# A Mamba-2 mixer and a mixture of experts in one kernel: BD and the gate logits reordered, and the mixer's last step with state updates first and the second four heads in other banks

## The chip, the core and the metric

One core of a Trainium2 chip runs the whole kernel in one launch. The metric is the device time of an execution in microseconds; the median of the runs is compared. TensorE, VectorE, ScalarE, GpSimd and SyncE run at the same time, each through its own queue in order, and wait for one another on semaphores. In profile rows they are PE (PEld for its weight loads), DVE, ACT, POOL and SP.

## The reference

Input u is 2 sequences of 2048 tokens with 512 channels. Both halves of the layer add to the residual:

```python
x = u + mixer(layernorm(u))
x = x + experts(layernorm(x))
```

The mixer projects each token to a gate z (1024 channels), to xBC (1152 channels: x in 8 heads of 128, B and C of 64 each) and to dt (8 heads). xBC goes through a causal convolution of four taps and a silu. Then the state space recurrence runs over the tokens, here in chunks of 128:

```python
Y_diag = C B^T * exp(segment sums of A dt) @ (x dt)        # inside a chunk
state  = decay * state + B^T decayed to the chunk's end @ (x dt)
Y_off  = C decayed from the chunk's start @ state          # from chunks before
y = rmsnorm((Y_diag + Y_off + D x) * silu(z)) @ W_out
```

The second half is a mixture of 12 experts: a softmax over gate logits of the normed x, the two best experts per token, each with a capacity of 427 places, a gated MLP of width 64, and a weighted add of its rows into the output.

## The kernel before

Two blocks of code follow each other: the function `mixer` and the function `experts`. Only the mixer is touched. It goes over 16 blocks of 256 tokens (Q = 2 tiles of 128), alternating between the two sequences b. Its 17 steps are a software pipeline. Step n does the **front** of block n (projections of xBC and z, convolution, silu, dt), the **back** of block m = n - 1 (the recurrence, the gating, the output projection) and the **end** of block n - 2 (residual, second layernorm, gate logits). Steps 2 to 15 have all three; step 16 has no front. Each engine has its own `step` function with its order written out by hand; TensorE's loop is unrolled.

PSUM's eight banks are named in pairs: TP (transposes, dt, gate logits), IP (projections), LB (segment sums, later the output projection), YB (B transposed, C B^T, states, heads, sums of squares).

What happens in a step, by function:

- TensorE's `b_turn` and `cb` (lines 479 to 490) write B transposed, decay sums and C B^T to YB; `ecs` (523) expands decays to LB; `seg(s)` (503, 504), four of them, makes segment sums of heads in LB; `states(q)` (513) makes the new state of tile q in YB from XD and BD; `heads(four)` (538, 542) makes four heads of Y from M, XD, CD and the states S, SM; `project(g)` (565) the output projection of two heads in three matmuls each; `squares` (550) sums of squares per token; `gate_turn` (458) transposes XN, and `gates` (467) makes the logits. `piece` (384) is one projection of 128 channels, 12 matmuls.
- VectorE's `c_decay` (1088, 1091) makes CD and ECE from LB, `b_decay` (1057) makes BD from YB[0] and ESUF, in two instructions; `cb_mask` (1082); `mix(s)` (1076) makes M from LB and the mask; `carry(q)` (1105) updates the state; `gated(g)` (1112, 1117) reads the heads from YB and multiplies by silu(z); `low_part(g)` (1122) splits off the low part for the output projection; `sums` and `output` (1127, 1135) close block n - 2; `norm2_stats`, `norm2_moments`, `norm2` (899, 906, 908, 886 to 895) are its second layernorm, `logit` (1015) copies its logits. `soft_w` (947) is a step of dt's softplus. `maxima`, `probabilities` and `choice` are the softmax and the choice of experts for the first 14 blocks, done in step 16.
- ScalarE's `suffix` writes ESUF and then ECT (721, 726), `decay(s)` (716) takes the exponential of a seg in place, `norm2` (665) writes XN, `xn_turned` (733) copies the transposed XN to XNT, `high(g)` (739) and `square(g)` (743) serve the output projection, `evac` (688, 696) empties a projection's bank.
- GpSimd's `step` (335) makes the segs' inputs in eight instructions, `squares` (353, 355) adds squares over heads.

XNT lies in the second half of M, so mix(2) waits for gates, and `gates` for XNT. heads(1) writes the same banks as heads(0) and waits for them to be read:

```python
else:
    pe.wait_ge(v_y, n * 4 + 2)
...
out = YB[k][:, g * BT + q * P:g * BT + (q + 1) * P]
```

VectorE's part of a step from c_decay on, before the change:

```python
c_decay, [norm2_stats, norm2_moments], soft_w, [norm1], [norm2],
b_decay, cb_mask, convs(0), mix 0, mix 1, convs(1, 2),
carry 0, [logit], carry 1, mix 2, mix 3, convs(3, 4), gated 0, gated 1
```

Of the kernel before, what the change touches and what calls it, by code (L numbers as in the profile page):

```python
# [23 lines left out]
P = 128  # L24
# [6 lines left out]
BT = 256  # L31
Q = BT // P
BLOCKS = TOK // BT
# [55 lines left out]
def mixer(nc, u, w_in, conv_w, conv_b, dt_b, a_log, d_skip, norm_w, w_out, gate, table, out_d, xn_d, TOP, REV, U):  # L89
# [5 lines left out]
    with ctx:  # L95
# [135 lines left out]
        def known(n):  # L231
            return isinstance(n, int)

        def slot(c):
# [141 lines left out]
        def _(pe):  # L376
# [149 lines left out]
            def heads(n, b, four):  # L526

                if four == 0:
                    pe.wait_ge(v_m, (n + 1) * 4)
                    pe.wait_ge(v_cd, (n + 1) * 2)  # L530
                    pe.wait_ge(v_s, n * 8 + 8)
                else:
                    pe.wait_ge(v_y, n * 4 + 2)
                for g in range(2):
                    for q in range(Q):
                        for k, h in enumerate(pair(2 * four + g)):
                            out = YB[k][:, g * BT + q * P:g * BT + (q + 1) * P]
                            nc.tensor.matmul(out, XD[:, q, h * P:(h + 1) * P], M[:, q, h, :], start=q == 0, stop=False, skip_group_check=True)  # L538
                    for q in range(Q):
                        for k, h in enumerate(pair(2 * four + g)):  # L540
                            out, half = YB[k][:, g * BT + q * P:g * BT + (q + 1) * P], slice(64 * k, 64 * k + 64)
                            mm = nc.tensor.matmul(out, S[b][q][half, h // 2, :], CD[half, h // 2, q * P:(q + 1) * P], start=False, stop=True,  # L542
                                                  skip_group_check=True)
                mm.then_inc(p_y, 1)
# [7 lines left out]

            def project(n, g):

                pe.wait_ge(a_gh, n * 4 + g + 1)
                pe.wait_ge(v_gl, n * 4 + g + 1)
                if g == 0:
                    pe.wait_ge(v_m, n * 4 + 4)
                if known(n) and n == 0 and g == 0:
                    pe.wait_ge(v_wo, HEADS)  # L560
                for q in range(Q):
                    t = slice(q * P, (q + 1) * P)
                    for k, h in enumerate(pair(g)):
                        for i, (x, w) in enumerate(((GH, OL), (GL, OH), (GH, OH))):
                            mm = nc.tensor.matmul(LB[q][:, :], x[g % 2][:, k, t], w[:, h, :], start=g == 0 and k == 0 and i == 0,  # L565
                                                  stop=g == 3 and k == 1 and i == 2)
                mm.then_inc(p_out, 1)

            def step(n, b):
# [30 lines left out]
                if end and front:  # L600
                    gate_turn(n - 2)
                if back:
                    states(m, 1)
                    seg(m, 2)
                    seg(m, 3)
                if end and front:
                    gates(n - 2)
                pieces(6)
# [23 lines left out]
                if end and not front:  # L632
                    gates(n - 2)
                if back:
                    project(m, 3)
                    squares(m, c)

            u_turn(0)
# [6 lines left out]
        def _(act):  # L645
# [120 lines left out]
            def step(n, b):  # L766
# [32 lines left out]
                evacs(4, 5)  # L799
                if not front:  # L800
                    exps(0)
                if back:
                    decay(m, 2)
                    decay(m, 3)
                if end and not front:
                    root(2, n - 2)
                    norm2(n - 2)
# [56 lines left out]
        def _(dve):  # L864
# [243 lines left out]
            def gated(n, b, g):  # L1108

                dve.wait_ge(p_y, n * 2 + g // 2 + 1)  # L1110
                for k, h in enumerate(pair(g)):
                    op = nc.vector.scalar_tensor_tensor(XC[b][:, h, :], XC[b][:, h, :], DSK[:, h:h + 1], YB[k][:, (g % 2) * BT:(g % 2 + 1) * BT],  # L1112
                                                        ALU.mult, ALU.add)
# [33 lines left out]
            def step(n, b):  # L1147
# [19 lines left out]
                if back:  # L1167
                    c_decay(m, c)
                if end and front:
                    norm2_stats(n - 2)  # L1170
                    norm2_moments(n - 2)
# [6 lines left out]
                if back:  # L1178
                    b_decay(m, c)
                    cb_mask(m)  # L1180
# [5 lines left out]
                if back and front:  # L1186
                    carry(m, c, 0)
                if end and front:
                    logit(n - 2, b)
                if back and front:  # L1190
                    carry(m, c, 1)
                if back and front:
                    mix(m, 2)
                    mix(m, 3)
                if not front:
                    maxima(0)
                    norm2_stats(n - 2)
                    norm2_moments(n - 2)
                convs(3, 4)
                if not back:  # L1200
                    norm1_stats(n + 1)
                if not front:
                    mix(m, 2)
                    mix(m, 3)
                    carry(m, c, 0)
                    probabilities(0)
                    carry(m, c, 1)
                if not front:
                    norm2(n - 2)
# [541 lines left out]
```

## Time and profile before

| what | us |
|---|---|
| median of 3 runs | 1231.23 (1230.97 to 1233.42) |
| the profiled execution | 1229.19 |
| its span | 1227.4 |
| TensorE matmuls busy | 1057.8 (86% of the span) |
| VectorE busy | 866.5 (71%) |
| ScalarE busy | 582.4 (47%) |
| GpSimd busy | 373.5 (30%) |

The mixer takes the first 1019 us of the span, the experts the rest. In the page's 40 slices TensorE is at 9 tenths or more in nearly all of the mixer. A busy TensorE is not one at its peak, since its matmuls are pipelined and overlap in the rows; a matmul's cost is better read from one start to the next. The same holds for instructions of the other engines that follow each other closely. The granted clock of TensorE (PEclk) is 1.00 at its full speed and 0.50 at its lower level.

### The profile page before, as it was taken

What the parts mean: (1) busy time and instruction counts of PE and PEld (TensorE: products, weight loads), DVE (VectorE), ACT (ScalarE), POOL (GpSimd) and SP (SyncE); (2) the same over time, 40 slices, a digit from 0 to 9 for tenths busy, and PEclk for the clock granted to TensorE, in tenths of its full rate; (3) what the DMA queues carried; (4) which work ended last, traced back from release to release, by engine and by line L of the source; (5) the groups of instructions that cost most, each with busy time, mean ns of one, the idle gap of its engine ahead of it and who ended that gap; (6) DMA issues with size and microseconds to landing.
All of it is one profiled execution on the core that took longest, in us unless ns stands there. A gap on an engine that the chain in (4) does not pass through costs nothing. (4 is left out here: it accounts for less than half of the span.)

```text
span 1227.4 us, 22206 instructions
## 1 busy us (share of the span) xinstructions
PE 1057.8 (86%) x7476; PEld 937.1 (76%) x7476; DVE 866.5 (71%) x2242; ACT 582.4 (47%) x1325; POOL 373.5 (30%) x322
## 2 busy tenths in 40 slices
PE   5899999999999999999999999999999663598740
PEld 4798888898989898989898989898988553475520
DVE  6886778777877777877777777777776658486520
ACT  5654545454545454545455454545544223285520
POOL 2404040404040404030303030303131214778863
PEclk9899999999999999999999999999999675598875
DMA  7100010100110101010102010202010201499875
GB/s 260 35 1 36 36 35 36 36 36 35 36 49 22 52 18 53 18 59 11 55 17 69 1 70 1 69 1 70 1 53 1 98 34 35 118 222 196 174 97 65
DMA packets 42906, 70.94 MB, mean 58 GB/s; under 512 B 7866, under 2 KB 14778, under 8 KB 42786
## 3 DMA queue, kind: packets, MB, share of 16 engines
q1 hardware_dynamic: 33490, 48.17, 11.6%
q0 software_dynamic: 9312, 21.44, 9.4%
q8 instruction: 58, 0.95, 0.3%
q14 instruction: 46, 0.38, 0.1%
HBM read 42.20 MB, written 28.44 MB: 58 GB/s over the span
## 5 line engine op out<-in xcount | busy, mean ns | idle before, releaser
L384 PE MATMUL bank<-uL,WH 128*128 128x256 f32 x1088 | 325.2, 299 | 6.6 <-ACT XC L696 5.0
L384 PE MATMUL bank<-uH,WL 128*128 128x256 f32 x1088 | 312.2, 287 | 0.0
L384 PE MATMUL bank<-uH,WH 128*128 128x256 f32 x1088 | 311.7, 287 | 0.0
L384 PEld LDWEIGHTS bank<-uL,WH 128*128 128x128 f32 x1088 | 210.4, 193 | 19.7 <-ACT XC L696 5.5
L384 PEld LDWEIGHTS bank<-uH,WL 128*128 128x128 f32 x1088 | 211.1, 194 | 1.4
L384 PEld LDWEIGHTS bank<-uH,WH 128*128 128x128 f32 x1088 | 211.0, 194 | 0.0
L991 DVE SCALAR_TENSOR_TENSOR XC<-RAW,CW,XC 128x256 f32<-128x256 f32 x384 | 171.4, 515 | 0.0
L344 POOL COPY S<-SN 128x512 f32<-128x512 f32 x16 | 12.9, 803 | 452.6 <-PE bank L542 452.6
L688 ACT COPY RAW<-bank 128x256 f32<-128x256 f32 x144 | 54.1, 376 | 146.9 <-PE bank L384 92.3
L353 POOL TENSOR_TENSOR XC<-XC 128x512 f32<-128x512 f32 x48 | 62.0, 1292 | 197.8 <-ACT XC L743 196.2
L565 PE MATMUL bank<-OL,GH 128*128 128x512 f32 x256 | 104.4, 408 | 0.8 <-ACT GH L739 0.8
L565 PE MATMUL bank<-OH,GH 128*128 128x512 f32 x256 | 101.4, 396 | 0.0
L565 PE MATMUL bank<-OH,GL 128*128 128x512 f32 x256 | 101.3, 396 | 0.0
L712 ACT ACTIVATE SZ<-bank 128x256 f32<-128x256 f32 x128 | 44.9, 373 | 102.7 <-PE bank L384 92.9
L1112 DVE SCALAR_TENSOR_TENSOR XC<-XC,DSK,bank 128x256 f32<-128x256 f32 x128 | 55.5, 474 | 41.9 <-PE bank L542 41.9
L1403 POOL DMA_INDIRECT out<-YS,TO x48 | 74.5, 1552 | 30.7 <-issue 17.0
L538 PE MATMUL bank<-M,XD 128*128 128x128 f32 x512 | 74.2, 290 | 7.6 <-DVE SN L1105 5.1
L706 ACT ACTIVATE XC<-XC 128x256 f32<-128x256 f32 x128 | 48.9, 413 | 56.6 <-DVE XC L991 56.4
L538 PEld LDWEIGHTS bank<-M,XD 128*128 128x128 f32 x512 | 65.2, 199 | 12.3 <-issue 6.0
L696 ACT ACTIVATE XC<-bank,CB_,CW 128x256 f32<-128x256 f32 x128 | 73.9, 577 | 0.0
L1122 DVE TENSOR_TENSOR GL<-XC,GH 128x512 fp32r<-128x512 f32 x64 | 45.1, 704 | 36.4 <-ACT GH L739 36.3
L513 PE MATMUL bank<-XD,BD 128*64 128x128 f32 x512 | 37.7, 293 | 31.7 <-DVE BD L1057 31.7
(227 smaller groups left out, 2249.2 us busy)
## 6 DMA issues: line engine op xcount, KB each, us to landing
U<-u SPq DMA_DIRECT2D x16, 512.0 KB, 3.7
X<-u SPq DMA_DIRECT2D x16, 512.0 KB, 3.8
out<-X SPq DMA_DIRECT2D x16, 512.0 KB, 2.8
normed<-XN SPq DMA_DIRECT2D x16, 512.0 KB, 2.8
W<-w SPq DMA_DIRECT2D x12, 256.0 KB, 3.5
W<-w SPq DMA_DIRECT2D x24, 128.0 KB, 4.4
XC<-w_in SPq DMA_DIRECT2D x2, 512.0 KB, 5.8
XD<-w_in SPq DMA_DIRECT2D x2, 512.0 KB, 7.6
```

What stands on the lines that cost most here:

```text
L353: pool.tensor_tensor(XC[b][:, two(0), :], XC[b][:, two(0), :], XC[b][:, two(g), :], ALU.add).then_inc(g_part, 1)
L384: mm = nc.tensor.matmul(out, w[:, c, wcols], x[:, c, ucols], start=k == 0, stop=k == 3 * DC - 1)
L538: nc.tensor.matmul(out, XD[:, q, h * P:(h + 1) * P], M[:, q, h, :], start=q == 0, stop=False, skip_group_check=True)
L565: mm = nc.tensor.matmul(LB[q][:, :], x[g % 2][:, k, t], w[:, h, :], start=g == 0 and k == 0 and i == 0, stop=g == 3 and k == 1 and i == 2)
L688: nc.scalar.copy(RAW[:, slot(c), 3:3 + BT], src).then_inc(a_raw, 1)
L696: nc.scalar.activation(dst, src, ACT.Identity, bias=CB_[:, c:c + 1], scale=CW[:, c, 3:4]).then_inc(a_piece, 1)
L706: nc.scalar.activation(XC[b][:, c - 1, :], XC[b][:, c - 1, :], ACT.Silu).then_inc(a_silu, 1)
L712: nc.scalar.activation(SZ[:, GATE[k], :], IP[(NX + k + 1) % 2][:, 0:BT], ACT.Silu).then_inc(a_piece, 1)
L991: op = nc.vector.scalar_tensor_tensor(dst, RAW[:, slot(c), k:k + BT], CW[:, c, k:k + 1], dst, ALU.mult, ALU.add)
L1112: op = nc.vector.scalar_tensor_tensor(XC[b][:, h, :], XC[b][:, h, :], DSK[:, h:h + 1], YB[k][:, (g % 2) * BT:(g % 2 + 1) * BT], ALU.mult, ...
L1122: nc.vector.tensor_tensor(GL[g % 2][:, :, :], XC[b][:, two(g), :], GH[g % 2][:, :, :].bitcast(F32), ALU.subtract).then_inc(v_gl, 1)
L1403: pool.indirect_dma_start(out_d, bass.IndirectOffsetOnAxis(ap=TO[r][0:WIDTH[q], q:q + 1], axis=0), YS[r][0:WIDTH[q], q, :], None, compute_ ...
```

## The change

On TensorE, in steps with front, back and end, `gates(n - 2)` moves from behind `seg(2)` and `seg(3)` to ahead of them, still behind `states(1)`. In the last step `states(1)` moves behind the two segs, heads(1) writes to the banks IP instead of YB and waits for the projections' last reader instead of `gated`, and `squares` goes between the two halves of `project(3)`. ScalarE's `exps(0)` in the last step moves behind two decays.

On VectorE, `b_decay` moves up to stand right behind `c_decay` in every step, and `logit` moves from between the two carries to behind `convs(3, 4)`. In the last step `carry(0)`, `mix(2)`, `mix(3)` and `carry(1)` come first, and the softmax of the first 14 blocks and the second norm of block 14 follow. `gated` reads heads 4 to 7 of the last block from IP. No instruction is added or removed.

```diff
--- before.py
+++ after.py
@@ -231,6 +231,12 @@
         def known(n):
             return isinstance(n, int)
 
+        def last(n):
+            return known(n) and n == BLOCKS - 1
+
+        def yb(n, four):
+            return IP if last(n) and four else YB
+
         def slot(c):
             return (c - 1) % RING
 
@@ -529,16 +535,19 @@
                     pe.wait_ge(v_m, (n + 1) * 4)
                     pe.wait_ge(v_cd, (n + 1) * 2)
                     pe.wait_ge(v_s, n * 8 + 8)
+                elif last(n):
+                    pe.wait_ge(a_piece, BLOCKS * NC)
                 else:
                     pe.wait_ge(v_y, n * 4 + 2)
+                Y = yb(n, four)
                 for g in range(2):
                     for q in range(Q):
                         for k, h in enumerate(pair(2 * four + g)):
-                            out = YB[k][:, g * BT + q * P:g * BT + (q + 1) * P]
+                            out = Y[k][:, g * BT + q * P:g * BT + (q + 1) * P]
                             nc.tensor.matmul(out, XD[:, q, h * P:(h + 1) * P], M[:, q, h, :], start=q == 0, stop=False, skip_group_check=True)
                     for q in range(Q):
                         for k, h in enumerate(pair(2 * four + g)):
-                            out, half = YB[k][:, g * BT + q * P:g * BT + (q + 1) * P], slice(64 * k, 64 * k + 64)
+                            out, half = Y[k][:, g * BT + q * P:g * BT + (q + 1) * P], slice(64 * k, 64 * k + 64)
                             mm = nc.tensor.matmul(out, S[b][q][half, h // 2, :], CD[half, h // 2, q * P:(q + 1) * P], start=False, stop=True,
                                                   skip_group_check=True)
                 mm.then_inc(p_y, 1)
@@ -550,7 +559,7 @@
                     mm = nc.tensor.matmul(YB[0][:, q:q + 1], XC[b][:, pair(0)[0], q * P:(q + 1) * P], ones, start=True, stop=True)
                 mm.then_inc(p_ss, 1)
 
-            def project(n, g):
+            def project(n, g, parts_of=range(Q)):
 
                 pe.wait_ge(a_gh, n * 4 + g + 1)
                 pe.wait_ge(v_gl, n * 4 + g + 1)
@@ -558,13 +567,14 @@
                     pe.wait_ge(v_m, n * 4 + 4)
                 if known(n) and n == 0 and g == 0:
                     pe.wait_ge(v_wo, HEADS)
-                for q in range(Q):
+                for q in parts_of:
                     t = slice(q * P, (q + 1) * P)
                     for k, h in enumerate(pair(g)):
                         for i, (x, w) in enumerate(((GH, OL), (GL, OH), (GH, OH))):
                             mm = nc.tensor.matmul(LB[q][:, :], x[g % 2][:, k, t], w[:, h, :], start=g == 0 and k == 0 and i == 0,
                                                   stop=g == 3 and k == 1 and i == 2)
-                mm.then_inc(p_out, 1)
+                if q == Q - 1:
+                    mm.then_inc(p_out, 1)
 
             def step(n, b):
                 front, back, end, more = parts(n, b)
@@ -599,12 +609,15 @@
                 pieces(5)
                 if end and front:
                     gate_turn(n - 2)
-                if back:
+                if back and front:
                     states(m, 1)
+                if end and front:
+                    gates(n - 2)
+                if back:
                     seg(m, 2)
                     seg(m, 3)
-                if end and front:
-                    gates(n - 2)
+                if not front:
+                    states(m, 1)
                 pieces(6)
                 pieces(7, 8)
                 if back:
@@ -631,9 +644,13 @@
                     project(m, 2)
                 if end and not front:
                     gates(n - 2)
-                if back:
+                if back and front:
                     project(m, 3)
                     squares(m, c)
+                if not front:
+                    project(m, 3, (0,))
+                    squares(m, c)
+                    project(m, 3, (1,))
 
             u_turn(0)
             for n in range(BLOCKS + 1):
@@ -797,11 +814,11 @@
                 if end and front:
                     xn_turned(n - 2)
                 evacs(4, 5)
+                if back:
+                    decay(m, 2)
+                    decay(m, 3)
                 if not front:
                     exps(0)
-                if back:
-                    decay(m, 2)
-                    decay(m, 3)
                 if end and not front:
                     root(2, n - 2)
                     norm2(n - 2)
@@ -1109,7 +1126,8 @@
 
                 dve.wait_ge(p_y, n * 2 + g // 2 + 1)
                 for k, h in enumerate(pair(g)):
-                    op = nc.vector.scalar_tensor_tensor(XC[b][:, h, :], XC[b][:, h, :], DSK[:, h:h + 1], YB[k][:, (g % 2) * BT:(g % 2 + 1) * BT],
+                    op = nc.vector.scalar_tensor_tensor(XC[b][:, h, :], XC[b][:, h, :], DSK[:, h:h + 1],
+                                                        yb(n, g // 2)[k][:, (g % 2) * BT:(g % 2 + 1) * BT],
                                                         ALU.mult, ALU.add)
                 op.then_inc(v_y, 1)
                 dve.wait_ge(v_y, n * 4 + g + 1)
@@ -1166,6 +1184,7 @@
                     soft_a(n, b)
                 if back:
                     c_decay(m, c)
+                    b_decay(m, c)
                 if end and front:
                     norm2_stats(n - 2)
                     norm2_moments(n - 2)
@@ -1176,7 +1195,6 @@
                 if end and front:
                     norm2(n - 2)
                 if back:
-                    b_decay(m, c)
                     cb_mask(m)
                 convs(0)
                 if back:
@@ -1185,27 +1203,25 @@
                 convs(1, 2)
                 if back and front:
                     carry(m, c, 0)
-                if end and front:
-                    logit(n - 2, b)
                 if back and front:
                     carry(m, c, 1)
                 if back and front:
                     mix(m, 2)
                     mix(m, 3)
+                convs(3, 4)
+                if end and front:
+                    logit(n - 2, b)
+                if not back:
+                    norm1_stats(n + 1)
                 if not front:
+                    carry(m, c, 0)
+                    mix(m, 2)
+                    mix(m, 3)
+                    carry(m, c, 1)
                     maxima(0)
                     norm2_stats(n - 2)
                     norm2_moments(n - 2)
-                convs(3, 4)
-                if not back:
-                    norm1_stats(n + 1)
-                if not front:
-                    mix(m, 2)
-                    mix(m, 3)
-                    carry(m, c, 0)
                     probabilities(0)
-                    carry(m, c, 1)
-                if not front:
                     norm2(n - 2)
                 if back:
                     gated(m, c, 0)
```

## Rows read from the trace of the kernel before

**Rows 1.** Waits of TensorE, 76 to 950 us: total us, times, longest us.
```profile
PE bank L513 <- DVE BD L1057: 31.7, 14, 2.4
```

**Rows 2.** Timeline of VectorE, two steps: start, us, engine, line, out<-in, idle before.
```profile
423.52 0.16 DVE L947 TENSOR_SCALAR TV<-TV 128x16 f32<-128x16 f32 x1
...
481.16 1.28 DVE L899 BATCH_NORM_STATS2 ST6b<-X 128x6 f32<-128x512 f32 x2
...
482.81 0.72 DVE L908 TENSOR_SCALAR RS<-MVb 128x2 f32<-128x2 f32 x1
...
483.45 1.09 DVE L947 TENSOR_SCALAR TV<-TV 128x16 f32<-128x16 f32 x1
...
486.18 1.29 DVE L1057 TENSOR_TENSOR BD<-bank,ESUF 128x512 f32<-128x512 f32 x2
...
496.51 1.29 DVE L1076 TENSOR_TENSOR M<-bank,CBM 128x512 f32<-128x512 f32 x2
```

**Rows 3.** Timeline of TensorE, the step whose states start at 487.61.
```profile
487.61 1.09 PE L513 MATMUL bank<-XD,BD 128*64 128x128 f32 x16 [2.44 <-DVE BD L1057]
...
490.16 1.04 PE L458 MATMUL bank<-TAB,XN 128*128 128x128 f32 x8
...
491.13 1.09 PE L513 MATMUL bank<-XD,BD 128*64 128x128 f32 x16
...
499.24 1.05 PE L538 MATMUL bank<-M,XD 128*128 128x128 f32 x8
```

**Rows 4.** Timeline of ScalarE and of GpSimd, the same step.
```profile
486.29 1.52 ACT L665 ACTIVATE XN<-X,RS 128x512 f32<-128x512 f32 x2 [1.17 <-DVE RS L895]
...
487.71 1.05 ACT L716 ACTIVATE bank<-bank 128x512 f32<-128x512 f32 x2
...
490.85 1.07 ACT L733 COPY M<-bank 128x512 f32<-128x512 f32 x2 [2.09 <-PE bank L458]
...
483.47 1.04 POOL L335 TENSOR_TENSOR GL<-A1L,TAB 128x512 fp32r<-128x512 f32 x1
```

**Rows 5.** Timeline of TensorE, two other steps.
```profile
546.79 1.47 PE L513 MATMUL bank<-XD,BD 128*64 128x128 f32 x16 [2.30 <-DVE BD L1057]
...
550.86 1.04 PE L458 MATMUL bank<-TAB,XN 128*128 128x128 f32 x8
...
907.12 1.09 PE L513 MATMUL bank<-XD,BD 128*64 128x128 f32 x16 [1.29 <-DVE BD L1057]
```

**Rows 6.** Busy us (instructions) by stretch: PE, PEld, DVE, ACT, POOL; PEclk, DMA, GB/s.
```profile
60.00:119.00 59.00, 58.95 (x450) 53.20 (x449) 44.77 (x123) 29.25 (x71) 9.89 (x10) 1.00 0.05 19
...
547.50:549.50 2.00, 2.00 (x14) 1.67 (x11) 1.93 (x5) 0.45 (x1) 0.00 (x0) 0.50 0.68 262
```

**Rows 7.** Timeline of TensorE, the mixer's last step.
```profile
959.79 3.68 PE L513 MATMUL bank<-XD,BD 128*64 128x128 f32 x32
...
964.38 0.39 PE L504 MATMUL bank<-GL,lowR 128*128 128x512 f32 x1
...
969.90 2.05 PE L538 MATMUL bank<-M,XD 128*128 128x128 f32 x8 [5.13 <-DVE SN L1105]
...
977.79 2.08 PE L538 MATMUL bank<-M,XD 128*128 128x128 f32 x8 [2.48 <-DVE XC L1112]
...
984.11 0.56 PE L565 MATMUL bank<-OL,GH 128*128 128x512 f32 x1
...
988.08 0.47 PE L565 MATMUL bank<-OL,GH 128*128 128x512 f32 x1 [0.84 <-ACT GH L739]
```

**Rows 8.** Timeline of VectorE, the mixer's last step.
```profile
968.63 1.12 DVE L1105 SCALAR_TENSOR_TENSOR SN<-SM,ECE,bank 128x128 f32<-128x128 f32 x4
...
975.35 0.87 DVE L1112 SCALAR_TENSOR_TENSOR XC<-XC,DSK,bank 128x256 f32<-128x256 f32 x2 [4.74 <-PE bank L542]
...
993.29 0.69 DVE L1122 TENSOR_TENSOR GL<-XC,GH 128x512 fp32r<-128x512 f32 x1 [4.60 <-ACT GH L739]
...
1000.92 0.15 DVE L1127 TENSOR_SCALAR RS<-bank 128x2 f32<-128x2 f32 x1
```

More of the change, by code:

```diff
@@ L601, in step @@
                     gate_turn(n - 2)
+                if back and front:
+                    states(m, 1)
+                if end and front:
+                    gates(n - 2)
                 if back:
-                    states(m, 1)
                     seg(m, 2)
                     seg(m, 3)
-                if end and front:
-                    gates(n - 2)
+                if not front:
+                    states(m, 1)
                 pieces(6)
@@ L799, in step @@
                 evacs(4, 5)
-                if not front:
-                    exps(0)
                 if back:
@@ L804, in step @@
                     decay(m, 3)
+                if not front:
+                    exps(0)
                 if end and not front:
@@ L1198, in step @@
                     norm2_moments(n - 2)
-                convs(3, 4)
-                if not back:
-                    norm1_stats(n + 1)
-                if not front:
-                    mix(m, 2)
-                    mix(m, 3)
-                    carry(m, c, 0)
                     probabilities(0)
-                    carry(m, c, 1)
-                if not front:
                     norm2(n - 2)
```

## Prediction

> **What bounds the kernel now.** I read the span first, then the list of TensorE's waits over the loop's steps, then one step on four engines, then the same place in other steps, and last the step that ends the mixer.
>
> The profiled execution took 1229.2 us with a span of 1227.4; the median of the runs is 1231.2, so a sum made on the trace has 2.0 added at its end. Until about 950 us TensorE is the bound: in a step without a wait it is busy 58.95 of 59 us [rows 6]. From 76 to 950 us it has one kind of wait only [rows 1]: 14 times, 31.7 us in all, the first state matmul (line 513) waits for BD, which b_decay writes (line 1057). Those are the 14 steps that have the front of block n, the back of n-1 and the end of n-2. 13 of them wait 2.2 to 2.4 us, the last 1.3 [rows 3, 5].
>
> One of them in detail. TensorE wants BD at 487.61 - 2.44 = 485.17 [rows 3]. VectorE writes it from 486.18 [rows 2]; before it stand norm2's statistics, soft_w and two refinements, from 481.16 on, and none of these is an input of BD. The clock makes the stall dearer: in 8 of the 14 steps the granted clock falls to its lower level (1.2 of 2.4 GHz) behind this gap. The step at 546.79 is one: from line 513 to the gate transposes (line 458) it takes 4.07 us, against 2.55 in the step at 487.61 [rows 3, 5], and the granted clock reads 0.50 [rows 6]. A fall costs 1.5 us. Elsewhere in the loop's steps I find none.
>
> The last step (16, from 950 us) has no projections of a next block to fill it. TensorE stands 5.13 us before the first four heads, for the second carry, and 2.48 us before the second four, for VectorE to read the banks YB [rows 7].
>
> **Part 1: BD before norm2's statistics (14 steps).** b_decay's two instructions take 1.29 us, 1.20 to the next start. They can now start at 481.16 and are done by 482.5 [rows 2], 2.7 us before TensorE asks. Their inputs are there: ScalarE writes ESUF before ECT, and c_decay, which stays ahead, comes only behind ECT. The wait of 31.7 us goes; what is late next?
>
> XN is. Everything from the statistics to norm2's refinement moves back by 1.2 us, ScalarE's XN follows it (486.29, 1.52 long), and gate_turn waits for XN. But two instructions in this line are held by GpSimd: line 908 ends at 483.53, line 947 at 484.54, and GpSimd's last instruction of the step ends at 484.51 [rows 2, 4]; with GpSimd nearly or wholly done, line 947 takes 0.16 instead of 1.09 at 423.52 [rows 2]. Moved back, line 908 starts at 484.03, is held 0.5 instead of 0.72, and line 947 runs free: soft_w ends near 484.65, 0.1 later than now. In the steps of the other pattern (the one at 423.52) the same working gives 0.3. So XN ends at 487.9 to 488.1. TensorE comes to gate_turn at 485.17 + 2.55 = 487.72. It waits 0.2 to 0.4 us; I take 0.3. The ends are 0 (XN not later) and 1.3 (XN later by the full 1.2). If the 0.72 and 1.09 were the instructions' own time, the sum below would be 36 instead of 49. The Trainium skill (SBUF — State Buffer, "Which ops grab the shared pair") has a lock that VectorE or GpSimd holds for a whole instruction; a tensor_scalar can want it, and a tensor_tensor meets GpSimd's reads when both its inputs are in SBUF, which BD's are not. By that rule the 0.1 stands, and the trace's two held instructions agree with it.
>
> The 13 long waits give (31.7 - 1.3)/13 - 0.3 = 2.04 each, 26.5; in the last of the 14, whose wait is short, XN comes in time and its 1.3 goes whole: **28 us** (ends 15 and 32). With gaps of 0.3 us the clock should not fall: the step with a gap of 1.3 us had no fall. 8 x 1.5 = **12 us** (ends 0 and 12).
>
> **Part 2: gates before seg(2), seg(3); logit after convs(3, 4).** On TensorE this is a swap of equal work. gates needs XNT: its copies end 1.76 us after gate_turn starts (490.85 + 1.07 - 490.16), TensorE arrives 1.99 after it (491.13 + 1.02 - 490.16) [rows 3, 4]. ScalarE has the two decays (1.05) between XN and the copies; with XN at 487.9 they end at 488.9, when the second half of the transposes ends. Cost 0, at most 0.3 a step. On VectorE logit no longer stands between the carries. The cover for all behind it is mix(3): it ends at 497.80 now [rows 2], near 496 once BD no longer stands behind norm2 (1.1 earlier) and logit with its wait is out of the way (0.7 or more). TensorE comes to heads at 499.24 - 2.1 = 497.1: 1.1 us to spare; beyond that a delay counts one for one. The logits are wanted only by x_turn, much later. Worth 0 by itself.
>
> **Part 3: the last step.** TensorE's states and segs are the same work in another order, from 959.79 to 964.77 [rows 7]; the second states end it instead of the segs. So carry(1), 1.12 us [rows 8], ends near 965.9; now it stands behind mixes, the first carry and two softmax groups and ends at 969.75. The mixes come ahead of it: the segs are done 3.68/2 earlier, near 963, and two decays (1.05) and two mixes (1.29) [rows 2, 4] fit in before 965. heads(0) starts at 966.0, **3.9 earlier**. heads(1) writes to IP, whose last reader finished in the step before, so it follows at once. Four heads take 6.3 us at the lower clock level (977.79 to 984.11) and half of it, 3.2, at the full one: a group of eight takes 2.07 or 1.05 [rows 3, 7]. So heads' end lies between 966.0 + 6.4 = 972.4 and 966.0 + 12.6 = 978.6. Behind a gap of some 1.3 us I expect one fall or none: 974 to 975, against 984.1 now. VectorE's work up to norm2 ends at 975.35 - 4.74 = 970.6 now [rows 8] and stays near that, so gated(0) is ready when heads(0) is, and gated(2) when heads(1) is. project(1) starts 4.0 us behind heads' end (984.11 to 988.08), through gated and low_part; that distance stays. From low_part(3) to sums(15) VectorE needs 7.63 us (993.29 to 1000.92) without idling, nearly all choice; the squares, moved ahead of half a project, were ready before that and give nothing. The shift of low_part(3) is then the step's gain: **9 us** (ends 5.5 and 10). The tail and the experts follow sums(15) at the same distance.
>
> **Sum:** 28 + 12 + 9 = 49. 1229.2 - 49 = 1180.2 on the trace, 1182 for the median.
>
> **The rivals.**
> A, as above: 1182; its own range is 1176 to 1190, from 25 to 30 for the waits, 10 to 12 for the clock and 5.5 to 10 for the last step.
> B, the clock still falls in as many steps: 12 less, 1194. Against it: the stretch of 59 us without a gap (60 to 119 us) stays at 1.00 [rows 6].
> C, a wait takes the place of the one removed: XN is 1.2 later and gate_turn waits 1.3, or mix(3) is late at heads by as much. 13 x 1.0 less, 1195; with falls besides, 1207. For it: XN is the next late input in every step. Against it: the two held instructions.
> D, slower: TensorE without gaps is granted less. Price: 14 steps of 57 us, 800 us, at a clock of 0.90 cost 89, so 1182 + 89 = 1271; it decides below a mean clock of 0.94. Against it: 58.95 of 59 us busy at 1.00 [rows 6]. The Trainium skill (TensorE: Matmul & The Clock Gate, the warning on a peak-current limiter) tells of such a limit from the third busy core of a die on and says that one or two never trip it; this kernel has one, and the row agrees.
> E, BD waits for something else than its place in VectorE's order: then only the last step gains, 1222. Against it: VectorE ran into BD without idling [rows 2].
>
> **How the numbers follow.** A 0.65, B 0.12, C 0.14, D 0.03, E 0.04, and 0.02 for a balance near zero. The forecast is A's, 1182. From 1175 to 1199 the range takes in A, B and the milder form of C with their bounds; D, E and C with falls are left out. A difference under 0.2% cannot be told from none. Faster 0.95, same 0.02, slower 0.03.
>
> **What would show it.** In the changed profile: no wait of line 513's matmul for BD in the loop; a wait of line 458's transposes for XN of 0.2 to 0.4 us in 13 steps (1.3 would be C); lines 908 and 947 held for half as long or less; the granted clock at 1.00 in each of the loop's steps, and every step about 57.1 us long instead of 59.2 or 60.7; no wait of heads for mixes; in the last step a wait of some 1.3 us before heads(0), none before heads(1), and sums(15) about 9 us nearer to the step's start. The prediction is wrong if a new wait of TensorE above 1 us appears in the loop, or if the lower clock level comes back without a gap.

## The result and the profile after

The changed kernel takes 1179.65 us (median of 4 runs, 1176.97 to 1183.40); the kernel before, on the same chip, took 1231.10 (1226.56 to 1233.42). The ratio is 0.9589, with a 95% interval of 0.9545 to 0.9632: faster by 4.1%. The forecast was 1182, range 1175 to 1199. The profiled execution took 1176.97 us with a span of 1175.2; against the 1227.4 of before that is 52.2 less, where the forecast had 49.

VectorE writes the row statistics of each block and of the closing part with one instruction, sums (line 1127 before, 1145 now). Its starts cut the span into stages that can be set side by side:

| stage, us | before | after | difference |
|---|---|---|---|
| start, to the first sums | 111.39 | 111.47 | +0.1 |
| loop, 14 steps, to the 15th sums | 839.22 | 798.97 | -40.3 |
| last step, to the 16th sums | 50.31 | 40.69 | -9.6 |
| from there to the end of the span | 226.48 | 224.07 | -2.4 |

Lines move by 6 to 18: states is 519 now (513), gate_turn 464 (458), heads 547 (538), project 574 (565), b_decay 1074 (1057), norm2's two statistics instructions 916 and 925 (899, 908), soft_w's held one 964 (947).

The busy time by stretch (its columns are those of [rows 6]) of the kernel after: the loop, the last step, one step from states to states.

```profile
111.47:910.44 798.97, 796.14 (x6096) 718.33 (x6094) 619.65 (x1710) 420.74 (x974) 191.58 (x182) 1.00 0.11 37
910.44:951.13 40.69, 31.23 (x196) 24.40 (x196) 31.70 (x71) 11.45 (x23) 13.63 (x13) 0.92 0.20 74
466.86:523.97 57.11, 56.95 (x437) 51.38 (x436) 44.65 (x123) 30.19 (x71) 13.64 (x13) 1.00 0.11 38
```

The same two stretches of the kernel before:

```profile
111.39:950.61 839.22, 806.72 (x6096) 730.79 (x6094) 633.85 (x1711) 420.49 (x974) 191.37 (x182) 0.98 0.10 35
950.61:1000.92 50.31, 36.43 (x196) 29.75 (x196) 31.29 (x72) 11.36 (x23) 13.62 (x13) 0.76 0.15 60
```

In the loop TensorE's busy time fell by 10.6 us with the same 6096 matmuls, as the clock reads 1.00 throughout now. The other 29.7 us were idle time: 32.5 before, 2.8 after. (Counted by the length of the steps, further below, the clock's part is 12.8 and that of the waits 27.5: the rows of matmuls reach into the short new waits, so part of these counts as busy.) In the last step the clock rose from 0.76 to 0.92. One stretch at the lower level is left there, ahead of the heads:

```profile
916.20:922.80 6.60, 5.65 (x24) 3.86 (x24) 4.90 (x14) 1.68 (x3) 5.45 (x6) 0.50 0.00 0
```

**The loop.** The waits of TensorE from 76 to 910 us, which answer to [rows 1], are one line:

```profile
PE bank L464 <- ACT XN L682: 1.4, 7, 0.3
```

No wait for BD is left, and the transposes of gate_turn wait for XN instead. VectorE in one step, and one instruction in the next (compare [rows 2]):

```profile
462.90 1.28 DVE L1074 TENSOR_TENSOR BD<-bank,ESUF 128x512 f32<-128x512 f32 x2
464.10 1.27 DVE L916 BATCH_NORM_STATS2 ST6b<-X 128x6 f32<-128x512 f32 x2
...
465.74 0.53 DVE L925 TENSOR_SCALAR RS<-MVb 128x2 f32<-128x2 f32 x1
466.19 0.16 DVE L964 TENSOR_SCALAR TV<-TV 128x16 f32<-128x16 f32 x1
...
523.31 0.17 DVE L925 TENSOR_SCALAR RS<-MVb 128x2 f32<-128x2 f32 x1
```

GpSimd's last instruction and ScalarE's XN in the first of the two:

```profile
465.21 1.04 POOL L341 TENSOR_TENSOR GL<-A1L,TAB 128x512 fp32r<-128x512 f32 x1
468.10 1.52 ACT L682 ACTIVATE XN<-X,RS 128x512 f32<-128x512 f32 x2 [1.17 <-DVE RS L912]
```

TensorE in both (compare [rows 3, 5]):

```profile
466.86 1.09 PE L519 MATMUL bank<-XD,BD 128*64 128x128 f32 x16
469.68 1.09 PE L464 MATMUL bank<-TAB,XN 128*128 128x128 f32 x8
...
523.97 1.09 PE L519 MATMUL bank<-XD,BD 128*64 128x128 f32 x16
526.88 1.09 PE L464 MATMUL bank<-TAB,XN 128*128 128x128 f32 x8 [0.20 <-ACT XN L682]
```

BD is written ahead of the statistics. Line 925 ends at 466.27, just behind GpSimd's instruction (465.21 + 1.04 = 466.25), and line 964 runs in its own 0.16. From states to gate_turn TensorE takes 469.68 - 466.86 = 2.82 and 526.88 - 523.97 = 2.91 us, where 2.55 is the undisturbed distance: XN costs 0.27 and 0.36 here, and 0.24 to 0.44 over the 13 steps, 0.32 in the mean. The list of waits puts down less: it counts only 7 of the 13, and of each only the idle time that the matmul rows before it leave (0.20 where the start came 0.36 later).

**The last step.** TensorE (compare [rows 7]):

```profile
925.62 1.13 PE L547 MATMUL bank<-M,XD 128*128 128x128 f32 x8 [1.49 <-DVE SN L1122]
...
929.06 1.16 PE L547 MATMUL bank<-M,XD 128*128 128x128 f32 x8
...
934.62 0.47 PE L574 MATMUL bank<-OL,GH 128*128 128x512 f32 x1 [2.03 <-ACT GH L756]
...
938.28 0.47 PE L574 MATMUL bank<-OL,GH 128*128 128x512 f32 x1 [0.61 <-DVE GL L1140]
```

VectorE, from its first reading of the heads' banks to the last low_part and the sums that close the stage (compare [rows 8]):

```profile
930.37 0.87 DVE L1129 SCALAR_TENSOR_TENSOR XC<-XC,DSK,bank 128x256 f32<-128x256 f32 x2
...
943.49 0.69 DVE L1140 TENSOR_TENSOR GL<-XC,GH 128x512 fp32r<-128x512 f32 x1 [4.39 <-ACT GH L756]
...
951.13 0.15 DVE L1145 TENSOR_SCALAR RS<-bank 128x2 f32<-128x2 f32 x1
```

The wait before the first heads is 1.49 instead of 5.13, that before the second heads is gone, and the heads run at the full clock: 1.13 to 1.16 for a group of eight where it was 1.62 to 2.08. Now TensorE stands 2.03 before project instead, since VectorE comes to the heads' banks only at 930.37.

### The profile page after: what moved, and what is told of

Read it like the earlier page. It is cut to its first block and busy times, and to the rows that moved or that the text cites. A ratio compares the mean times of both kernels' runs of the same rounds, so it can differ in the third digit from the quotient of the medians.

```text
span 1175.2 us, 22208 instructions
## 1 busy us (share of the span) xinstructions
PE 1040.4 (89%) x7476; PEld 918.1 (78%) x7476; DVE 853.0 (73%) x2242; ACT 582.8 (50%) x1325; POOL 373.2 (32%) x322
## 5 line engine op out<-in xcount | busy, mean ns | idle before, releaser
L390 PE MATMUL bank<-uL,WH 128*128 128x256 f32 x1088 | 319.5, 294 | 6.6 <-ACT XC L713 5.0
L390 PE MATMUL bank<-uH,WL 128*128 128x256 f32 x1088 | 307.9, 283 | 0.0
L390 PE MATMUL bank<-uH,WH 128*128 128x256 f32 x1088 | 307.5, 283 | 0.0
L390 PEld LDWEIGHTS bank<-uL,WH 128*128 128x128 f32 x1088 | 206.5, 190 | 19.8 <-ACT XC L713 5.5
L390 PEld LDWEIGHTS bank<-uH,WL 128*128 128x128 f32 x1088 | 206.8, 190 | 2.1
L390 PEld LDWEIGHTS bank<-uH,WH 128*128 128x128 f32 x1088 | 206.7, 190 | 0.0
L350 POOL COPY S<-SN 128x512 f32<-128x512 f32 x16 | 12.8, 802 | 400.8 <-PE bank L551 400.8
L547 PE MATMUL bank<-M,XD 128*128 128x128 f32 x512 | 71.0, 282 | 1.5 <-DVE SN L1122 1.5
L547 PEld LDWEIGHTS bank<-M,XD 128*128 128x128 f32 x512 | 62.3, 191 | 5.7 <-issue 1.7
L341 POOL TENSOR_TENSOR AH<-A1H,TAB 128x512 fp32r<-128x512 f32 x32 | 37.7, 1177 | 87.6 <-DVE X L1153 67.8
```

Of the source, the lines that this page charges most:

```text
L390: mm = nc.tensor.matmul(out, w[:, c, wcols], x[:, c, ucols], start=k == 0, stop=k == 3 * DC - 1)
```

## Experiments: each part alone

All tables below cut the span by sums as above; "start" and "loop" end at the same instructions in each kernel.

**bd_only**: the kernel before with b_decay moved, and nothing else.

```diff
                     c_decay(m, c)
+                    b_decay(m, c)
...
-                    b_decay(m, c)
                     cb_mask(m)
```

> Only b_decay moves up behind c_decay; all else as before. Theory (BD's place made the gap and the gap made the clock fall; the other reorderings are worth nothing): no wait of the state matmuls for BD, no fall of the clock in the loop, sums(14) at 910 to 911 us instead of 950.6, the last step (sums(14) to sums(15)) unchanged at 50.3, the time about 1190. Rival (the gates' and logits' reordering carries part of it): gates stay behind the segs, logit waits between the carries, mix(3) comes late and heads waits 0.5 to 1 us a step: sums(14) at 917 to 924, the time 1197 to 1204.

**logits_only**: the kernel before with gates ahead of the segs and logit behind the last convolutions.

```diff
                     states(m, 1)
+                if end and front:
+                    gates(n - 2)
+                if back:
                     seg(m, 2)
                     seg(m, 3)
-                if end and front:
-                    gates(n - 2)
...
-                if end and front:
-                    logit(n - 2, b)
...
                 convs(3, 4)
+                if end and front:
+                    logit(n - 2, b)
```

> Only gates moves ahead of seg(2) and seg(3), and logit behind convs(3, 4), in every step that has them; BD and the last step as before. Theory: worth nothing by itself; the wait for BD stays (14 times, some 31 us), the clock falls in 6 to 9 steps, sums(14) at 949 to 952, last step 50.3, ratio 1.000 within 0.003. Rival (VectorE's waits for logits, 22 us in the loop before, are on the path): sums(14) earlier by 10 us or more.

**last_only**: the changed kernel with those two undone, so that the last step alone is new.

```diff
                     c_decay(m, c)
-                    b_decay(m, c)
...
+                    b_decay(m, c)
                     cb_mask(m)
...
-                if end and front:
-                    gates(n - 2)
                 if back:
                     seg(m, 2)
                     seg(m, 3)
+                if end and front:
+                    gates(n - 2)
...
+                if end and front:
+                    logit(n - 2, b)
                 if back and front:
                     carry(m, c, 1)
...
                 convs(3, 4)
-                if end and front:
-                    logit(n - 2, b)
```

> Only the last step's changes (states, mixes and carries first, heads 4 to 7 in the projections' banks, squares between the halves of project(3)); the loop as before. Theory: sums(14) at 949 to 952 with 6 to 9 falls of the clock, the last step 40.7 instead of 50.3, the time 9 to 10 us less, near 1221. Rival (the last step gained because the loop reached it without a gap): 45 or more for the last step.

| kernel | median us | ratio to before, 95% | start | loop | last step |
|---|---|---|---|---|---|
| before | 1230.60 | | 111.39 | 839.22 | 50.31 |
| bd_only | 1192.90 | 0.9664 (0.9617 to 0.9712) | 118.79 | 798.97 | 50.00 |
| logits_only | 1232.61 | 1.0004 (0.9976 to 1.0032) | 119.48 | 839.42 | 50.21 |
| last_only | 1221.74 | 0.9931 (0.9907 to 0.9956) | 111.09 | 839.26 | 41.05 |
| after (beside other runs of before, 1231.10) | 1179.65 | 0.9589 (0.9545 to 0.9632) | 111.47 | 798.97 | 40.69 |

The move of BD alone gives a loop of 798.97 us, the same as the whole change; the logits alone leave it at 839.42, within 0.2 of before; the last step alone takes 41.05. The waits of TensorE in the loop say the same: from 76 to 950 us, logits_only

```profile
PE bank L513 <- DVE BD L1058: 31.9, 14, 2.5
```

and last_only

```profile
PE bank L519 <- DVE BD L1074: 31.8, 14, 2.4
```

In bd_only, from 70 to 970 us, the wait for BD is gone, and those of the last step stand as in [rows 7]:

```profile
PE bank L538 <- DVE SN L1105: 5.1, 1, 5.1
PE bank L538 <- DVE XC L1112: 2.5, 1, 2.5
...
PE bank L458 <- ACT XN L665: 1.6, 8, 0.3
```

So the loop's 40 us are BD's, the last step's 9 are the last step's, and the reordered logits are worth nothing measurable, neither alone nor beside BD. One number doesn't belong: the start took 111 us in some profiles and 119 in others, and not by what was changed. Its code differs by the place of `b_decay` in step 1 alone: with the new place it took 118.79 and 111.47, with the old one 111.39, 119.48 and 111.09. That is taken up below.

## Experiments: the two halves of the last step

**yb_again**: the changed kernel, but the second four heads write to YB again, and wait for its readers.

```diff
         def yb(n, four):
-            return IP if last(n) and four else YB
+            return YB
...
-                elif last(n):
-                    pe.wait_ge(a_piece, BLOCKS * NC)
```

> The changed kernel, but the second four heads write to YB again and wait until VectorE has read the first four. Theory (both the earlier carry and the other banks count, and VectorE's gated is the next limit): heads(1) starts 3.5 to 4 us later, at VectorE's last read of the first four, the last step takes 42.5 to 46 instead of 40.7 (the upper end with a fall of the clock behind the gap), the loop stays at 910.5. Rival A (VectorE is late anyway, the banks give nothing): 40.7. Rival B (the banks give all of it): 50.

**softmax_first**: the changed kernel, but in the last step VectorE and ScalarE keep the order of before.

```diff
                 if not front:
-                    carry(m, c, 0)
-                    mix(m, 2)
-                    mix(m, 3)
-                    carry(m, c, 1)
                     maxima(0)
                     norm2_stats(n - 2)
                     norm2_moments(n - 2)
+                    mix(m, 2)
+                    mix(m, 3)
+                    carry(m, c, 0)
                     probabilities(0)
+                    carry(m, c, 1)
                     norm2(n - 2)
```

(On ScalarE, exps(0) stands ahead of the two decays again.)

> The changed kernel, but in the last step VectorE (and ScalarE's exps) has the order of before: softmax and norm2's statistics ahead of mixes and carries; TensorE's order and the other banks stay. Theory: carry(1) and with it heads(0) some 4 us later, heads(1) follows without a wait, gated(0) waits for heads(0) instead of VectorE's own work: the last step 43 to 45 instead of 40.7. Rival (the same work in another order ends at the same time on VectorE, so the order is worth nothing): 40.7 to 41.2.

One execution of each: yb_again 1189.55 us with a last step of 44.18, softmax_first 1183.16 with 43.95, against 40.69 and 41.05 in two profiles of the changed kernel. TensorE's second heads of yb_again, in its last step:

```profile
940.14 1.63 PE L545 MATMUL bank<-M,XD 128*128 128x128 f32 x8 [3.67 <-DVE XC L1127]
```

TensorE's first heads of softmax_first:

```profile
930.11 2.04 PE L547 MATMUL bank<-M,XD 128*128 128x128 f32 x8 [4.70 <-DVE SN L1122]
```

Each half is needed: without other banks the second heads wait 3.67 us for VectorE, without VectorE's order the first wait 4.70 for the second carry, and the heads behind that gap start at the lower clock (2.04 for a group). Each takes back about 3 of the 9 to 10 us. What the rest belongs to is not shown: TensorE's own order and the squares were not tried alone, and the two halves were not undone together.

## Experiments: what a gap of TensorE costs

The prediction rests on two claims that can be tested by going back in steps: XN is the next late input, and short gaps leave the clock alone. So one, two or three reads of X2 into a buffer that nothing uses were put ahead of norm2's statistics, 0.60 us each (their wait is norm2_stats' own), which move XN and nothing that TensorE wants earlier.

**more1, more2, more3** (k is 1, 2, 3):

```diff
                 if end and front:
+                    dve.wait_ge(v_out, (n - 2) * 2 + 2)
+                    for k in range(1):
+                        nc.vector.bn_stats(JUNK[:, k, :], X2[:, 0, :])
                     norm2_stats(n - 2)
```

> The changed kernel with one more bn_stats (0.60 us from start to start, its result unused) on VectorE ahead of norm2's statistics in each of the 14 steps. Theory (XN is the next late input, and line 925 is held by GpSimd in every second step): in the steps where it is held 0.5 us now, XN moves by 0.2 only, in the others by 0.6; TensorE's wait at the gate transposes becomes 0.5 and 0.95 by turns, the loop 5 to 6 us longer, no fall of the clock. Rival 1 (the long duration of line 925 is its own): 0.6 in every step, 0.9 everywhere, 7.8 us. Rival 2 (XN has slack): no change.

> The same with two more bn_stats (1.2 us): waits at the gate transposes of 1.1 and 1.55 by turns, the loop 13 us longer than the changed kernel's. For the clock: theory (the fall needs a gap about as long as the one before, 2.2 us or more): none. Rival (a gap of 1 to 1.5 us at this place is enough): 1.5 us more in each step with a fall, the loop up to 30 us longer.

> The same with three more bn_stats (1.8 us): waits of 1.7 and 2.15 by turns, the loop 21 us longer by the waits alone. For the clock: theory: falls in a few steps, those with the longer gap, 1.5 us each, so 21 to 30 us in all. Rival (falls depend on BD's place, not on the gap's length): none. If they come in half of the steps, the length of the gap decides it: 28 to 33.

| kernel | us, one execution | loop | loop minus 798.97 | listed wait for XN |
|---|---|---|---|---|
| more1 | 1185.21 | 805.69 | 6.7 | 8.7 in 14 waits |
| more2 | 1200.47 | 813.95 | 15.0 | 16.9 in 14 |
| more3 | 1217.87 | 839.65 | 40.7 | 25.2 in 14 |

TensorE's gate_turn in two neighbouring steps of more1:

```profile
415.32 1.09 PE L465 MATMUL bank<-TAB,XN 128*128 128x128 f32 x8 [0.79 <-ACT XN L683]
...
472.76 1.09 PE L465 MATMUL bank<-TAB,XN 128*128 128x128 f32 x8 [0.43 <-ACT XN L683]
```

The first 0.60 us cost 6.7, more than the 5 to 6 forecast, but not 14 x 0.60 = 8.4. From states to gate_turn eight of the 13 steps grow by 0.6 and five by 0.3; the last of the 14, where XN came in time, grows by 0.4. The five are those in which line 925 took 0.53. In more1 the same instruction (926) comes just behind GpSimd's last (467.98 + 1.04 = 469.02) and takes 0.17, once 0.24:

```profile
469.10 0.17 DVE L926 TENSOR_SCALAR RS<-MVb 128x2 f32<-128x2 f32 x1
```

```profile
467.98 1.04 POOL L342 TENSOR_TENSOR GL<-A1L,TAB 128x512 fp32r<-128x512 f32 x1
```

So the long duration was a hold and not the instruction's own time, and the hold hid half of the delay there. A second 0.60 costs 8.3 more: nothing hides it. So XN is the next late input, with no slack left in the 13 steps. At waits of up to 1.5 us the clock never falls: every full step of more2 takes 58.0 to 58.5 us.

more3 is where the working missed. Gaps of 1.6 and of 1.9 to 2.1 us alternate in most of the loop. A step without a fall grows by 1.5 or 1.8 us; over all 14 steps these waits give 23.2 of the 40.7. In 5 of the 13 steps the clock falls, all five behind the longer gap, which was foreseen, though three steps with the longer gap have no fall. But three of the five are 63.7 us long and two 60.6, where a step with the same gap and no fall takes 59.0: a fall costs 4.7 or 1.6, not 1.5 each time, 17.4 us in all. TensorE in one of the long steps of more3, and the busy time in the stretch behind the gap:

```profile
187.19 1.09 PE L465 MATMUL bank<-TAB,XN 128*128 128x128 f32 x8 [1.96 <-ACT XN L683]
...
189.96 3.59 PE L474 MATMUL bank<-GW,M 128*128 128x12 f32 x16
```

```profile
189.00:198.00 9.00, 9.00 (x43) 8.28 (x40) 7.32 (x23) 2.83 (x7) 0.00 (x0) 0.50 0.27 80
```

The clock stays at its lower level for these 9 us, though TensorE has work in all of them, and gates take 3.59 us instead of 1.96. One of the two short falls, with busy time behind its gap:

```profile
427.13 1.82 PE L465 MATMUL bank<-TAB,XN 128*128 128x128 f32 x8 [1.98 <-ACT XN L683]
```

```profile
427.50:430.50 3.00, 3.00 (x23) 2.62 (x21) 2.96 (x9) 2.45 (x6) 0.00 (x0) 0.50 0.48 176
430.80:436.50 5.70, 5.70 (x47) 5.52 (x46) 5.45 (x17) 2.75 (x6) 0.00 (x0) 1.00 0.28 95
```

Here the clock is back at 1.00 after some 3 us, and the fall costs the 1.6 us of the kernel before. The gap (1.98 against 1.96) and the matmuls behind it are the same in both steps, so neither the gap's length nor the order of the work explains why one fall lasts about three times as long as the other. That stays open.

## Experiments: the start, and a faster kernel

The runs of the changed kernel spread over 6 us, and most of what differs between two profiles of it is the start (7.4 of 8.8 us). Before `dts` of step 1, the projection for dt, TensorE has a gap until VectorE has written uL (at 57.07 us in the first profile below), and the stretch behind it shows what the clock did. The changed kernel's profile with the start of 111.47, TensorE and busy time by stretch:

```profile
57.17 0.28 PE L413 MATMUL bank<-uL,WD 128*16 128x256 f32 x1 [1.89 <-issue]
```

```profile
59.00:72.00 13.00, 13.00 (x106) 11.88 (x104) 11.58 (x37) 6.05 (x17) 0.00 (x0) 1.00 0.05 20
```

The same kernel's profile with the start of 118.90 (after_again):

```profile
58.65 0.28 PE L413 MATMUL bank<-uL,WD 128*16 128x256 f32 x1 [1.89 <-issue]
```

```profile
59.00:72.00 13.00, 13.00 (x61) 11.50 (x59) 7.92 (x19) 2.98 (x10) 1.15 (x1) 0.55 0.17 63
```

The gap is 1.89 us in both; behind it the clock stayed in one and fell in the other, where it reads 0.50 from 60.2 to 73.9 us. In all eleven profiles without the move below, the kernel before and the experiments included, this gap is 1.89 to 1.91 us. In five the clock fell behind it, and their starts take 117.1 to 119.5 us; in the other six it stayed, and the starts take 111.1 to 113.0.

**after_again** is the changed kernel once more, run five times beside the next two. **fill_start** moves dts further back in step 1, so that b_turn and cb fill the gap.

```diff
-                if front:
+                if front and n != 1:
                     dts(n)
                 if back:
                     b_turn(m, c)
                     cb(m, c)
+                if n == 1:
+                    dts(n)
```

> The changed kernel once more, to stand beside the two below on the same chip. The stages in its trace: loop 799.0 us, last step 40.7, sums(15) to the experts' first instruction 18.6; the start (to the first sums) 111 to 119, by whether the clock falls behind the gap at 57 us. Ratio to the kernel before 0.955 to 0.963.

> The changed kernel, and in step 1 alone b_turn and cb stand ahead of dts, in the gap of 1.9 us in which TensorE waits for uL. Theory (the scatter between runs comes from that gap: in some runs the clock falls behind it and stays low for 13 us): the gap shrinks to 0.3 or less, no fall, the start 109.5 to 111 in every run, the runs lie closer together (within 4 us instead of 7) and the median is 2 to 5 us less. Rival (the fall at the start has another cause): the start still varies by 7 us, the median 1 to 2 us less.

**three** adds two moves to fill_start. In the loop, cb_mask and norm2 come ahead of norm1 on VectorE (and on ScalarE norm2's root ahead of soft), to take the last 0.3 us off XN. In the last step the two choices go behind the last norm2.

```diff
                     soft_w(n)
-                if back and front and more:
-                    norm1(n + 1)
-                if end and front:
-                    norm2(n - 2)
                 if back:
                     cb_mask(m)
+                if end and front:
+                    norm2(n - 2)
+                if back and front and more:
+                    norm1(n + 1)
...
-                if not front:
-                    choice(0, 0)
-                    choice(0, 1)
...
             norm2(BLOCKS - 1)
+            choice(0, 0)
+            choice(0, 1)
             logit(BLOCKS - 1, 1)
```

> The changed kernel with three more moves: the one of fill_start; in the loop norm2's refinement ahead of norm1's, cb_mask in front of both, and ScalarE's logarithm and exponential for norm2 ahead of the softplus step; in the last step choice(0) behind the last norm2, where VectorE waits 7.9 us. Theory (XN is the loop's last late input, choice is the last step's): XN 0.3 earlier, no wait at the gate transposes, loop 795 to 796.5 instead of 799.0; last step 38 to 38.5 instead of 40.7 (then bound by the squares and project(3)); sums(15) to the experts' first instruction unchanged, as choice fits into the wait. In all 5 to 6 us less than fill_start. Rivals: VectorE's added wait for ScalarE makes mix(3) late (loop unchanged or longer); choice does not fit (the tail 1 us or more longer).

| kernel | median of 5, us | spread | ratio to before, 95% | start | loop | last step |
|---|---|---|---|---|---|---|
| after_again | 1182.92 | 1177.71 to 1185.78 | 0.9601 (0.9575 to 0.9628) | 118.90 | 798.95 | 41.05 |
| fill_start | 1176.02 | 1175.84 to 1178.26 | 0.9565 (0.9546 to 0.9584) | 109.05 | 798.96 | 41.15 |
| three | 1171.01 | 1169.83 to 1172.34 | 0.9521 (0.9503 to 0.9540) | 109.45 | 794.60 | 38.62 |

The same place and stretch of fill_start:

```profile
56.43 0.28 PE L413 MATMUL bank<-uL,WD 128*16 128x256 f32 x1 [0.38 <-issue]
```

```profile
59.00:72.00 13.00, 13.00 (x110) 11.72 (x111) 12.51 (x40) 6.01 (x18) 0.00 (x0) 1.00 0.01 3
```

The gap is 0.38 us, the clock stays at 1.00, and the spread shrinks from 8.1 us to 2.4. So the gap at 57 us makes most of the scatter. The median is 6.9 us lower, more than the 2 to 5 expected. With three, the loop shows no wait of TensorE from 76 to 904 us, its steps take 56.8 to 56.9 instead of 57.1 to 57.3, and the last step is 2.5 us shorter. It beats both kernels: 1171.01 us, 4.8% below before and 1.0% below the changed kernel beside it.

## Why the prediction came out, and where it missed

**The wait for BD, 28 us (Part 1): right.** The five steps of before without a fall took 59.18 us in the mean, the 13 steps after 57.17: 13 x 2.01 = 26.1, and 1.35 in the last of the 14, together 27.5. XN's new wait is 0.24 to 0.44, in the mean 0.32, against 0.3 taken. The reason held too: line 925 is held 0.53 where 0.5 was worked out, and line 964 runs free. In the other kind of step nothing is held and the 0.36 is XN's own lateness. One sign was met only in part: lines 908 and 947 were to be held half as long or less, which is so of both together (0.36 us of hold against 1.48, beyond their own 0.16 to 0.17), but not of line 925 alone (0.36 against 0.55). The Trainium skill (SBUF — State Buffer, "Who interferes with whom") says that where a VectorE and a GpSimd instruction want the port pair they share, the one that issues first has it for the whole instruction and the other waits. Line 925's end, 0.02 us behind GpSimd's, agrees with that, and so does its 0.17 in more1. Rival C, 1195, falls by the 0.24 to 0.44, where it wanted 1.3; E, 1222, by bd_only's loop.

**The clock, 12 us: right.** The eight long steps of before were 1.6 us longer than the five others, 12.8 us; after, no step is long. B, 1194, is out. D, 1271, is out: 1.00 over 799 us of a full TensorE.

**The logits, 0 (Part 2): right.** logits_only moves the loop by 0.2 us; with bd_only's loop equal to the whole change's, it is worth nothing beside BD as well.

**The last step, 9 us (Part 3): the size came out at 9.6, through two misses that cancelled, which was luck.** To compare, times after are put 950.61 - 910.44 = 40.17 later. heads(0) starts at 965.8, forecast 966.0; the gap before it is 1.49, forecast some 1.3. But "one fall or none", from which heads' end was put at 974 to 975, was too late: with no fall behind that gap the second four begin at 929.06, each of their two groups with its carry part takes 1.73, and they end at 932.52, shifted 972.7. And the step "project(1) starts 4.0 us behind heads' end; that distance stays" failed: it is 938.28 - 932.52 = 5.8. The working had VectorE free in time ("gated(0) is ready when heads(0) is"); it comes to it at 930.37, 1.3 us after heads(0) ended, as the carries and the softmax stand before it in its own order. Shifted, that is 970.5, just as the working had it (970.6); what it had not set beside this is heads(0)'s end without a fall, 966.0 + 3.2 = 969.2 by its own figures. The heads end 1.3 to 2.3 earlier than the forecast, and project(1) stands 1.8 farther behind them. From low_part(3) to sums VectorE needs 951.13 - 943.49 = 7.64, forecast 7.63.

**The offset.** The experts' stretch is 2.4 us shorter in this profile. The same code took 205.5 to 207.9 us over the profiles of this study, so the change need have no part in it, and it makes up the difference of 52.2 to the sum of 49 together with the loop's 0.3 and the last step's 0.6. The median lies 2.7 above the profiled execution, where 2.0 was carried over; with the start's scatter of 8 us that figure was luck, and a second median of the same kernel is 1182.92.

**The price of a fall** was read as a constant, 1.5 us, from one place. It held there (1.6) and in two of the five falls of more3, and not in the other three (4.7).

## What to carry to other kernels

When a wait is taken away, work out what is late next, down to the instructions that another engine holds: what moves back under a hold is partly free, and a small deliberate delay (0.60 us, twice) shows where that cover ends. A gap can be worth more than its length: 14 waits of 31.7 us in all gave back 27.5 us of waiting and 12.8 of clock. Before a few microseconds are argued over, look for the stage whose length scatters with the same code, and fill the gap that the scatter hangs on.

## What was not expected of the hardware

- A fall of the granted clock has no single price. It cost 1.6 us behind BD's gap in the kernel before. Behind gaps of 1.96 to 1.98 us in more3, with the same matmuls behind each, it cost 1.6 us twice and 4.7 us three times; in the dear ones the clock read 0.50 over 9 us of a fully busy TensorE.
- Behind the same gap of 1.89 to 1.91 us at the start the clock fell in five profiles of eleven. In two executions of the changed kernel it read 1.00 and 0.55 over the same 13 us of a full TensorE, and the start took 7.4 us longer in the second (118.90 - 111.47).
- The length of the gap alone did not settle whether the clock fell: it did in 8 of 13 steps behind gaps of 2.2 to 2.4 us (before) and in 5 of 8 behind 1.9 to 2.1 (more3), but in none of five behind 1.6 (more3) and none of 13 behind 1.0 to 1.5 (more2).
